# A fused two-layer kernel: value transposes, maxima split, one output transpose and one routing rank moved in the step plan of its second attention

## The chip, the cores and the metric

The kernel runs on one core of one Trainium2 chip. The metric is the time of one execution on the device, in microseconds (us). The kernel before takes 600.01 us, the median of three runs (599.88 to 600.53).

## The reference, cut to what matters

Input `x` has 8 sequences of 256 tokens of width 128. Four stages follow each other, each with a residual sum and a layer norm: an attention with a second-order feature map, a feed-forward stage with two routed experts, a causal softmax attention (16 heads of width 8, rotary embedding), and a mixture of 8 experts with top-2 routing. The change touches only the third stage and what is woven into it of the fourth:

```python
q, k = _rope(q, k)
att = jnp.einsum('bhtd,bhsd->bhts', q, k) / math.sqrt(DH)
w = jax.nn.softmax(att + mask, axis=-1)
y = jnp.einsum('bhts,bhsd->bhtd', w, v)
x = _layernorm(x + y @ W_o)
topk_scores, topk_idx = jax.lax.top_k(x @ Wg.T, 2)
```

## The kernel before, in words

Everything is float32 in effect. The third stage is `attention1`. It treats 8 batches (sequences) of 16 heads, so 128 heads, one head per step `g` of a plan that all engines walk through in the same order; each engine has its own loop `for g in range(FIRST, LAST)`, with `if` tests that say which work falls on which step, and semaphores between the engines. Steps 0 to 127 are the heads; from step 104 on the cut of the causal mask goes from GpSimd (L1546) to VectorE (L1695); from step 130 on the expert tiles of the fourth stage run, one per step.

A head passes through these stations. TensorE computes the scores twice: once in the orientation that gives each query's maximum (lines 1865, 1867, 1871, 1877, for head `g + 23`), once transposed for the exponential (1869 and 1875, for head `g`). VectorE reduces the first to three maxima per row (1652, semaphore `max_done`); ScalarE exponentiates the second (1602, `e_ready`). TensorE may write scores of head `h` only when the maxima of head `h - 2` are reduced, and the transposed scores of head `g` only when the exponential of head `g - 2` is done (of `g - 4` from step 108 on). At even steps TensorE does its scores first and then the rest, at odd steps the rest first and then the scores (`scores` and `rest`, with `prepare` for projections), so scores come in pairs, an odd head and the even one behind it, and what stands between two pairs is the rest of an even step followed by that of the odd step.

Four heads make a quad `q`. At step 4q+6 TensorE multiplies its weights with the values (1904, "the value products"); at step 4q+7 ScalarE, behind that step's exponential, copies the result out (1608, `yq_ready`); at step 4q+9 (`TQ = 6`) TensorE transposes the copy, two 128x128 transposes (1913, "the value transposes"); at step 4q+10 VectorE divides by the denominators (1674, 1679, "the spread"). Per batch, with b the batch, at step 16b+30 and so on (`Z_AT`) TensorE transposes the normalized values again (1920, "z", into the bank `TR`), ScalarE copies them (1612), three steps later (`OUT_AT`) TensorE multiplies with the output matrix (1927, "o", into the bank `PJ`), VectorE adds the residual one step on (1685) and takes the norm's statistics two steps on (523, 527, 530), GpSimd computes the scale (1559 to 1562), and ScalarE applies it three steps on (1621), ahead of the exponential of the step after.

The maxima of a batch are joined and split into a rounded part and a rest on VectorE (1656, 1657, 1663, 1667, "the split") at step 16b-6 (`MAX - 2`), transposed by TensorE at step 16b-4 (1888, "m"), copied by ScalarE (1595) and laid by a DMA into the rows of the queries. Queries and keys of the next batches are prepared beside this: x transposed (856), projected (73 to 75) at steps that are 9 and 13 mod 16, rotated on VectorE a step later (891, 892), summed on GpSimd (900), rounded on ScalarE (907) ahead of an exponential, and stacked by DMAs of SyncE.

Of the fourth stage, per batch a transpose (964, "turn"), the gate's product (985) and its copy (991); per group of batches top-2 on VectorE and a rank by matmuls on TensorE (1050 to 1059), whose result VectorE reads one step on (1076, `rk_read`), then indirect DMAs of GpSimd (1138). The banks `TR` and `PJ` are shared: `use_order` writes down the order of their uses, and `bank_free` makes TensorE wait, before each use, for whoever reads the use before.

## Time and profile before

| | us |
|---|---|
| median of 3 runs | 600.01 |
| the profiled execution | 600.49 |
| its span, first to last instruction | 598.8 |
| attention1, its head steps (window 318 to 481) | 163 |
| TensorE busy over the span | 498.6 |
| VectorE busy over the span | 380.3 |
| GpSimd busy over the span | 287.1 |
| ScalarE busy over the span | 281.4 |

The span is what the rows below are counted in; 1.7 us of the profiled execution lie around it. A busy TensorE is not a TensorE at its peak, and no engine is busy all the time: the stage is a weave of four engines that wait for each other, so the chain of waits says more than the shares.

### The profile page before, as it was taken

Reading aid. Unit: us, or ns where it says so; the run is one execution under the profiler, and the core shown is the slowest. Engines: PE = TensorE matmul, PEld = TensorE weight load, DVE = VectorE, ACT = ScalarE, POOL = GpSimd, SP = SyncE. Lnnn points to the kernel's source line nnn. Section 1 sums busy time; section 2 is a strip of 40 time slices with the busy share of each in tenths; the row PEclk is TensorE's granted clock in tenths of the full one; section 3 lists DMA queues with packets and bytes.
Section 4 is the critical chain, followed back from the end, with each engine's and each line's share of the span. In section 5 each row is a group of like instructions: output and inputs, shape, how many; then the busy total and the mean of one; then the engine's idle time right before and its main releaser. Section 6 shows DMA issues by size and latency. Waiting matters only on the chain.

```text
span 598.8 us, 11916 instructions
## 1 busy us (share of the span) xinstructions
PE 498.6 (83%) x3946; PEld 370.6 (62%) x3946; DVE 380.3 (64%) x1133; ACT 281.4 (47%) x675; POOL 287.1 (48%) x387
## 2 busy tenths in 40 slices
PE   4799999999988779999978998888886887849840
PEld 3566677677666659989955666556554565637630
DVE  2468867877875563465465676687685857626536
ACT  3576655755752122222005555645554455426533
POOL 2165445545442161636473455556846444465440
PEclk9699999999997899999995899999996579879985
DMA  5971322222200279300222122211301111112225
GB/s 191 315 254 74 139 89 94 101 108 94 84 1 1 66 293 381 134 1 2 71 79 66 39 61 71 76 51 44 99 4 39 37 46 55 53 55 76 70 59 187
DMA packets 38117, 56.25 MB, mean 94 GB/s; under 512 B 6201, under 2 KB 21305, under 8 KB 37673
## 3 DMA queue, kind: packets, MB, share of 16 engines
q1 hardware_dynamic: 35208, 49.74, 25.3%
q0 software_dynamic: 2272, 4.69, 2.3%
q10 hardware_dynamic: 576, 1.05, 0.5%
q8 instruction: 33, 0.54, 0.4%
q14 instruction: 28, 0.22, 0.1%
HBM read 15.12 MB, written 14.52 MB: 50 GB/s over the span
## 4 chain that ended last, share of the span: by engine, by line
PE 46%; DVE 21%; POOL 10%; issue 10%; ACT 6%; DMA 4%; SPq 2%; another core or an unknown queue 1%; POOLq 0%; ACTq 0%; DVEq 0%
PE f_O L815 7%; PE a_MI L499 5%; POOL f_parts L1306 4%; DVE a_UA L380 4%; PE a_Y L451 4%; PE a_S L1867 2%; PE a_PJ L73 2%; PE a_S L437 2%; DVE a_rr L371 2%; PE a_YP L1904 2%; ACT a_UA L287 2%; PE f_H L73 2%; PE f_H L74 1%; PE f_H L75 1%; DVE a_m L1652 1%
## 5 line engine op out<-in xcount | busy, mean ns | idle before, releaser
L240 POOL TENSOR_TENSOR a_Y<-a_Y 128x256 f32<-128x256 f32 x64 | 59.5, 933 | 96.3 <-ACT a_Y L279 96.3
L380 DVE SCALAR_TENSOR_TENSOR a_UA<-a_UA,a_mask 128x768 f32<-128x768 f32 x64 | 68.2, 1074 | 27.2 <-ACT a_UA L287 26.7
L1652 DVE TENSOR_REDUCE a_m<-a_S 128x3 f32<-128x384 f32 x117 | 62.2, 551 | 32.1 <-PE a_S L1871 23.7
L287 ACT ACTIVATE a_UA<-a_S,a_one 128x768 f32<-128x768 f32 x64 | 57.7, 901 | 45.3 <-PE a_S L438 45.1
L1602 ACT ACTIVATE f_w<-a_ST 128x384 f32<-128x384 f32 x118 | 56.2, 490 | 41.5 <-PE a_ST L1875 35.4
L1546 POOL TENSOR_SCALAR_AFFINE_SELECT f_w<-f_w 128x256 f32<-128x256 f32 x104 | 41.8, 409 | 48.5 <-ACT f_w L1602 47.6
L451 PE MATMUL a_Y<-a_UA,a_V 128*64 128x256 f32 (+1 forms) x512 | 58.3, 351 | 0.0
L1306 POOL DMA_INDIRECT f_parts<-f_w,a_aim x39 | 37.4, 959 | 29.9 <-DVE f_w L1298 21.4
L815 PEld LDWEIGHTS f_O<-w,f_hid 128*128 128x128 f32 x384 | 48.4, 191 | 3.2
L815 PE MATMUL f_O<-w,f_hid 128*128 128x128 f32 x384 | 48.6, 275 | 0.0
L721 ACT ACTIVATE f_hid<-f_H,b 128x512 f32<-128x512 f32 x24 | 16.5, 687 | 56.9 <-PE f_H L75 56.9
L451 PEld LDWEIGHTS a_Y<-a_UA,a_V 128*64 128x64 f32 x512 | 32.1, 141 | 15.5 <-issue 1.5
L1869 PE MATMUL a_ST<-a_q,a_k 64*128 64x256 f32 x118 | 41.7, 391 | 0.0
L1867 PE MATMUL a_S<-a_k,a_q 64*128 64x256 f32 x105 | 36.0, 377 | 3.2 <-DVE a_m L1652 2.2
L761 DVE TENSOR_SCALAR f_hid<-f_H,b 128x512 f32<-128x512 f32 x24 | 17.7, 747 | 28.6 <-PE f_H L75 28.5
L499 PE MATMUL a_MI<-a_wog,a_YN 128*128 128x128 f32 x256 | 32.1, 286 | 1.9 <-DVE a_YN L357 1.9
L499 PEld LDWEIGHTS a_MI<-a_wog,a_YN 128*128 128x128 f32 x256 | 30.8, 200 | 3.0 <-DVE a_YN L357 3.0
L1904 PE MATMUL a_YP<-f_w,a_V 128*32 128x128 f32 (+1 forms) x512 | 31.8, 372 | 0.4 <-DVE f_w L1695 0.4
L1209 ACT ACTIVATE w_h<-a_ST 128x128 fp32r<-128x128 f32 x39 | 10.8, 278 | 43.5 <-PE a_ST L1202 22.8
L437 PE MATMUL a_S<-a_q,a_k 64*128 64x256 f32 x128 | 25.9, 398 | 5.2 <-DMA a_k<-a_c_l 5.2
L1867 PEld LDWEIGHTS a_S<-a_k,a_q 64*128 64x128 f32 x105 | 20.0, 191 | 15.5 <-issue 7.6
L1214 DVE TENSOR_TENSOR w_h<-a_ST,w_h 128x128 fp32r<-128x128 f32 x39 | 11.3, 289 | 27.3 <-ACT w_h L1209 17.9
(347 smaller groups left out, 1407.5 us busy)
## 6 DMA issues: line engine op xcount, KB each, us to landing
f_rows<-f_w SPq DMA_DIRECT2D x1, 8580.0 KB, 25.9
a_q<-a_c_h SPq DMA_DIRECT2D x16, 256.0 KB, 2.5
a_q<-a_c_l SPq DMA_DIRECT2D x16, 256.0 KB, 2.6
a_k<-a_c_h SPq DMA_DIRECT2D x16, 256.0 KB, 2.6
a_k<-a_c_l SPq DMA_DIRECT2D x16, 256.0 KB, 2.7
a_V<-f_rows SPq DMA_DIRECT2D x39, 65.0 KB
f_w<-in_f_w SPq DMA_DIRECT2D x1, 2048.0 KB, 8.5
a_q<-a_c_h SPq DMA_DIRECT2D x16, 128.0 KB
```

The source lines that it names most:

```text
L240: pool.tensor_tensor(Y2[:, v % 2, j, :], Y[:, v % 2, j, :], Y[:, v % 2, j, :], ALU.mult).then_inc(y2_ready, 1)
L287: act.activation(UA[:, j % 4, :, :], S[j % 2][:, :, 0:SW], ACT.Square, bias=one_col[:, 0:1], scale=0.25).then_inc(sq_done, 1)
L380: dve.scalar_tensor_tensor(UA[:, j % 4, :, :], UA[:, j % 4, :, :], 1.0, mask[:, None, :].to_broadcast([P, 2, SW]), ALU.add, ALU.mult).then ...
L451: i = pe.matmul(YP[j % 2][64 * par:64 * par + 64, t * P:L], V[:, v % 2, t, h * E0:(h + 1) * E0], UA[:, j % 4, par, cols], start=(t == 0), ...
L499: i = pe.matmul(MI[:, t * D:(t + 1) * D], YN[:, k, t * P:(t + 1) * P], w_og[:, k, :], start=(k == 0), stop=(k == NPAIR - 1))
L815: k = pe.matmul(O[i % 2][:, t * D:(t + 1) * D], hid[:, i % 2, c, t * P:(t + 1) * P], w2[:, c, :], start=(c == 0), stop=(c == NC - 1))
L1306: pool.indirect_dma_start(mem["parts"][:, :], bass.IndirectOffsetOnAxis(mem["aim"][:, slot:slot + 1], 0), mem["ys"][:, slot, :], None).the ...
L1546: pool.affine_select(out=v, in_=v, compare_op=ALU.is_ge, fill=0.0, base=0, pattern=[[0, 2], [1, P]], channel_multiplier=-1).then_inc(p_rea ...
L1602: act.activation(PT[:, g % 8, :], st_bank(g)[:, 0:SW], ACT.Exp, scale=D1 ** -0.5).then_inc(e_ready, 1)
L1652: dve.tensor_reduce(m3[:, b % 2, h % H1, :], s_bank(h)[:, 0:SW].rearrange("p (a n) -> p a n", a=3), AX.X, ALU.max).then_inc(max_done, 1)
L1867: pe.matmul(S[h % 2][:, 0:L], sq[:, P:L], sk[:, 0:L], start=not odd, stop=False, skip_group_check=True)
L1904: i = pe.matmul(YP[32 * i4:32 * i4 + 32, t * P:L], V1[:, b % 4, t, hg % H1, :], PT[:, hg % 8, cols], start=(t == 0), stop=(t == 1), skip_g ...
```

## The change

Five edits, all to when something happens in the plan of `attention1`; no instruction is added or dropped. The value transposes of quads 0 to 26 go from step 4q+9 to 4q+10 on TensorE, and their spread from 4q+10 to 4q+11 on VectorE; quads 27 to 31 stay. The split of the maxima goes from step 16b-6 to 16b-7. z of the seventh batch (b = 6) goes from step 120 to 122, and its o from 124 to 125. The rank of the first group (step 67) goes from bank `PJ` to bank `TR`.

```diff
--- before.py
+++ after.py
@@ -1415,9 +1415,9 @@
         EARLY = 2
         FIRST_V = -14
         MAX = 4
-        AV, TQ = 3, 6
-        Z_AT = (30, 46, 62, 78, 94, 110, 120, 134)
-        OUT_AT = (33, 49, 65, 81, 97, 113, 124, 136)
+        AV = 3
+        Z_AT = (30, 46, 62, 78, 94, 110, 122, 134)
+        OUT_AT = (33, 49, 65, 81, 97, 113, 125, 136)
 
         TURN = (40, 56, 72, 88, 104, 119, 130, 140)
         GATE = (43, 59, 75, 91, 107, 122, 132, 142)
@@ -1446,7 +1446,7 @@
         DVE_ZERO = 104
 
         def rank_bank(n):
-            return TR if n in (1, 2, 4) else PJ
+            return PJ if n in (3, 5) else TR
 
         def turn_bank(b):
             return PJ if b == 5 else TR
@@ -1485,6 +1485,12 @@
 
         def turned_at(g, lag):
             return step_in(Z_AT, g - lag)
+
+        def spread_at(g, lag=0):
+            first, rest = quad_at(g - lag, 7), quad_at(g - lag, 6)
+            if first is not None and first < NH // 4 - 5:
+                return first
+            return rest if rest is not None and rest >= NH // 4 - 5 else None
 
         def out_at(g, lag):
             return step_in(OUT_AT, g - lag)
@@ -1650,8 +1656,8 @@
                     if b >= 2 and h % H1 == 0:
                         dve.wait_ge(mm_ready, 2 * (b - 1))
                     dve.tensor_reduce(m3[:, b % 2, h % H1, :], s_bank(h)[:, 0:SW].rearrange("p (a n) -> p a n", a=3), AX.X, ALU.max).then_inc(max_done, 1)
-                if maxima_at(g, MAX - 2) is not None:
-                    b = maxima_at(g, MAX - 2)
+                if maxima_at(g, MAX - 3) is not None:
+                    b = maxima_at(g, MAX - 3)
                     dve.wait_ge(max_done, (b + 1) * H1)
                     dve.tensor_tensor(mm[:, 1, :], m3[:, b % 2, :, 0], m3[:, b % 2, :, 1], ALU.max).then_inc(mm_ready, 1)
                     dve.tensor_copy(mm[:, 0, :], m3[:, b % 2, :, 2]).then_inc(mm_ready, 1)
@@ -1666,7 +1672,7 @@
                     for t in range(2):
                         i = dve.tensor_tensor(mx[:, t, :, 1, :], by_pair[:, t], mx[:, t, :, 0, :].bitcast(F32), ALU.subtract)
                     i.then_inc(mx_ready, 1)
-                q = quad_at(g, TQ + 1)
+                q = spread_at(g, 1)
                 if q is not None:
                     b, qq = divmod(q, 4)
                     dve.wait_ge(yt_ready, q + 1)
@@ -1904,7 +1910,7 @@
                             i = pe.matmul(YP[32 * i4:32 * i4 + 32, t * P:L], V1[:, b % 4, t, hg % H1, :], PT[:, hg % 8, cols],
                                           start=(t == 0), stop=(t == 1), skip_group_check=True)
                     i.then_inc(y_ready, 1)
-                q = quad_at(g, TQ)
+                q = spread_at(g)
                 if q is not None:
                     pe.wait_ge(yq_ready, q + 1)
                     if q >= 1:
```

## Rows read from the trace of the kernel before

**Rows 1.** Waits in 320:530, TensorE: who <- for whom: us in total, times, longest us.

```profile
PE a_MI L1913 <- ACT w L1608: 12.0, 16, 2.5
...
PE a_TR L1888 <- DVE a_mx L1667: 2.0, 5, 0.5
```

**Rows 2.** Chain of waits, steps 35 to 43: start us, us, engine, tile, line.

```profile
364.81 0.40 DVE a_stats L523 x2
...
367.35 0.48 ACT XR L1621
...
372.28 0.40 DVE w L891
...
373.44 0.73 POOL w L900
```

**Rows 3.** Timeline, TensorE, steps 17 and 21: start, us, line, [idle before <-releaser].

```profile
344.12 0.44 PE L1913 MATMUL a_MI<-ident,w 128*128 128x128 f32 x2 [0.84 <-ACT w L1608]
...
347.75 0.44 PE L1913 MATMUL a_MI<-ident,w 128*128 128x128 f32 x2 [0.23 <-ACT w L1608]
```

**Rows 4.** Timeline, TensorE, step 41: transposes, and the odd scores behind them.

```profile
370.89 0.38 PE L1913 MATMUL a_MI<-ident,w 128*128 128x128 f32 x2
371.11 0.27 PE L1865 MATMUL a_S<-mask_b,ident_b 128*128 128x256 bf16 x1
```

**Rows 5.** Timeline, TensorE and ScalarE, step 33: transposes, o, and z's copy.

```profile
361.22 0.68 PE L1927 MATMUL a_PJ<-a_wo,w 128*128 128x128 f32 x4
...
360.69 0.39 ACT L1612 ACTIVATE w<-a_TR 128x256 f32<-128x256 f32 x1
```

**Rows 6.** Timeline, VectorE, step 34: the spread and the residual behind it.

```profile
363.36 0.20 DVE L1674 RECIPROCAL a_rden<-a_MI 128x8 f32<-128x8 f32 x1
...
363.80 0.41 DVE L1685 TENSOR_TENSOR RES<-a_PJ,XR 128x256 f32<-128x256 f32 x1
```

**Rows 7.** Timeline, VectorE, steps 106 and 10: the split, free and beside GpSimd's sum.

```profile
448.57 0.17 DVE L1656 TENSOR_TENSOR a_mm<-a_m 128x16 f32<-128x16 f32 x1
...
449.35 0.20 DVE L1674 RECIPROCAL a_rden<-a_MI 128x8 f32<-128x8 f32 x1
...
337.47 0.73 POOL L900 TENSOR_TENSOR w<-w 128x256 f32<-128x256 f32 x1
...
337.71 0.52 DVE L1656 TENSOR_TENSOR a_mm<-a_m 128x16 f32<-128x16 f32 x1
```

**Rows 8.** Timeline, TensorE, VectorE, GpSimd, steps 41 to 43: rotation, gate, mask cut, sum.

```profile
372.26 0.42 DVE L891 TENSOR_TENSOR w<-a_PJ,rope 128x256 f32<-128x256 f32 x1
...
373.06 0.61 PE L985 MATMUL a_PJ<-f_wg,w 128*128 128x8 f32 x4
...
373.04 0.41 POOL L1546 TENSOR_SCALAR_AFFINE_SELECT f_w<-f_w 128x256 f32<-128x256 f32 x1 [0.25 <-DVE w L892]
```

**Rows 9.** Timeline, TensorE and VectorE, steps 67 to 69: the first rank and its reader.

```profile
403.59 0.19 PE L1050 MATMUL a_PJ<-a_r_sel,a_r_before_b 128*128 128x32 bf16 x1 [0.73 <-DVE RES L1685]
...
404.63 0.38 PE L856 MATMUL a_TR<-ident,XR 128*128 128x128 f32 x2
...
406.19 0.18 DVE L1076 TENSOR_TENSOR b<-a_PJ,a_r_first 128x32 f32<-128x32 f32 x1
```

**Rows 10.** Timeline, TensorE, steps 113 and 120 to 124.

```profile
458.30 0.69 PE L1913 MATMUL a_MI<-ident,w 128*128 128x128 f32 x2 [2.50 <-ACT w L1608]
...
468.86 0.66 PE L1920 MATMUL a_TR<-ident,w 128*128 128x128 f32 x2 [1.09 <-issue]
...
470.73 1.51 PE L1904 MATMUL a_YP<-f_w,a_V 128*32 128x256 f32 x16 [0.16 <-DVE f_w L1695]
...
473.74 1.22 PE L1927 MATMUL a_PJ<-a_wo,w 128*128 128x128 f32 x4
```

**Rows 11.** Timeline, ScalarE, step 123: the copy that the transposes of step 125 need.

```profile
474.23 0.38 ACT L1608 ACTIVATE w<-a_YP 128x256 f32<-128x256 f32 x1
```

**Rows 12.** Windows: stretch and length, busy us (instructions) by engine, granted clock, DMA share, GB/s.

```profile
453.00:481.00 28.00, 22.33 (x167) 13.76 (x165) 20.36 (x108) 13.73 (x34) 13.16 (x17) 0.50 0.12 37
```

## The prediction, made before the changed kernel was run

> **What bounds the kernel now.** I read the waits of TensorE first, then the chain of waits, then the timeline step by step. The waits [rows 1] show the idle time that the change aims at: 12.0 us in 16 waits of TensorE in front of the value transposes, each for ScalarE's copy, and 2.0 us in 5 waits in front of m, each for the split. Taken at its word that is 14 us. The chain [rows 2] says how little of it is a bound. In every batch with a norm it runs over VectorE's maxima, the statistics (L523) and ScalarE's scaling (L1621) at steps 35 to 37, and then over the rotations (L891) and GpSimd's sum (L900) at steps 42 and 43. So in a steady batch VectorE's order of work ends last, and two of the five edits put work in front of exactly these links.
>
> **The size of the moved pieces.** Without a wait, the two value transposes take TensorE 371.11 - 370.89 = 0.22 us [rows 4]. Spread ahead of the residual takes VectorE 363.80 - 363.36 = 0.44 us [rows 6]. The split takes 449.35 - 448.57 = 0.78 us when nothing disturbs it [rows 7]. No moved step issues a DMA: m stays where it is, so the DMA of its rows and SyncE's queue are unchanged; on GpSimd only the three scale operations of the seventh batch come one step later, with no send of that step behind them.
>
> **Part 1, steps 9 to 31, no norm yet.** The transposes leave steps 9, 13, 25 and 29 with no wait before them: 0.22 us each comes free, 0.88. Where they enter, at 10, 14, 26 and 30, VectorE or the rotation behind it is later, so they cost nothing there; uncovered they cost 0.22 each. At steps 17 and 21 a wait of 0.84 and 0.23 goes too [rows 3]. The even scores behind them still need the exponential that ScalarE does behind the same copy, so of 1.06 and 0.45 I take 0.34 and 0.35 (bounds 0 and the whole), less 0.22 each at 18 and 22: -0.25 together. The split, moved ahead of the rotation, delays the maxima of step 10 by 0.78, and the scores of step 12 wait for them; m's wait goes: +0.06 per batch, two batches. Sum: -0.88 - 0.25 + 0.12 = -1.0 us.
>
> **Part 2, three batches, steps 33 to 80.** At step 33 the transposes' wait is worth almost nothing: o behind them needs z's copy, which ends at 360.69 + 0.39 = 361.08, and o started at 361.22 [rows 5]. That gives 0.14. At step 34 the transposes come between value products and scores, +0.22. At step 35 the spread now stands in front of the statistics, +0.44 (before, it stood in front of the residual, and behind the residual VectorE met the next scores with no time lost). Statistics, scale, ScalarE's scaling and the exponential of step 37 move by -0.14 + 0.22 + 0.44 = +0.52; the wait of step 37 and the entry at 38 lie beside that. Step 41 gives 0.22. Then the split stands between the maxima of step 41 and the rotations, which start at once behind them, and the gate's product at 373.06 is already released by the rotation [rows 8]: +0.78. GpSimd gets part of it back, because the mask cut of 0.41 that stood before its sum [rows 8] is then done earlier, but TensorE behind the gate does not; I take +0.51 (bounds 0.37 and 0.78). Step 45 gives 0.22, and the entry at 46 is covered by the sum on GpSimd. Per batch 0.52 - 0.22 + 0.51 - 0.22 = +0.6, twice +1.2.
>
> In the third of them the rank comes in. Its wait of 0.73 for the residual goes [rows 9], so the statistics come at 0.52 - 0.73 = -0.2. But the transposes of x at step 69, at 404.63, now use the rank's bank, and their new wait lasts until VectorE has read it, 406.19 + 0.18 = 406.4 [rows 9], or 406.2 with the shift. That is 1.6 later for x; less the 0.45 that stood behind it and is gone, about +1.1 for the scores of step 69; the transposes at 70 add 0.2; the waits that stood behind (estimated as 1.1 us in three places up to step 72) take it up. Left +0.2 (bounds -0.2 and +1.3). Then -0.22 at 73 and +0.47 for the split, with GpSimd's sends behind it: +0.45. Part 2: 1.2 + 0.45 = +1.65 us.
>
> **Parts 3 and 4.** Steps 81 to 96 have no rotation behind the split. GpSimd's sends end last ahead of the norm, so +0.15 there; the exits at 89 and 93 give 0.45 and 0.36, the entries at 90 and 94 take 0.22 each, o at 97 gives 0.14: -0.4. Steps 97 to 108: +0.52 for the norm again, -0.45 at 105, +0.1 for the entry at 106: +0.2.
>
> **Part 5, steps 109 to 113.** The largest wait, 2.50 us at 458.30 [rows 10], is for the copy behind an exponential that came late; o behind it needs the next copy of ScalarE, so only the transposes' own time goes, 0.69 at half clock less its overlap, 0.45. What that gives VectorE, the spread at step 115 takes back before the value products of step 122 (470.73, which wait for VectorE's mask cut [rows 10]); I keep -0.45 for the part of it that may last (bounds -2.5 and +0.4).
>
> **Part 6, z of the seventh batch.** z waited 1.09 us at 468.86 [rows 10]. That wait covers nothing late: behind it the value products still waited for VectorE. So the wait is slack, and z (0.66, some 0.5 without overlap) lies in it. At step 122 z stands behind the value products, on the path: +0.5. Before, o (1.22 at half clock) followed at 473.74 in the time in which ScalarE made the copy that ends at 474.23 + 0.38 = 474.61 [rows 10, 11]. At step 125 o comes behind the transposes of that copy, and TensorE has nothing in the meantime: about +1.0 (bounds 0 and 1.22). I take +1.5 for both; from below the bound is -1.09, if the value products come earlier.
>
> **Sum.** -1.0 + 1.65 - 0.4 + 0.2 - 0.45 + 1.5 = +1.5 us. What comes behind step 130 is a chain through the same engines and moves as a whole. The profiled execution took 600.49 us (span 598.8, 1.7 around it) and becomes 602.0; it lies 0.5 above the median of the three runs, 600.01, which becomes **601.5 us**.
>
> **The Trainium skill at the split.** The split's first operation took 0.17 us alone and 0.52 beside GpSimd's sum, and ended at 338.23 where the sum ended at 338.20 [rows 7]. The Trainium skill ("SBUF — State Buffer", Who interferes with whom) says that a VectorE instruction with two SBUF inputs and a GpSimd instruction that reads SBUF lock each other out of a shared port for the whole instruction; the trace agrees. By this rule the split, moved ahead of the rotations, no longer meets the sum, and costs 0.78; without it, it would cost 1.1 and the sum would be about 1 us larger.
>
> **Rivals.**
>
> *The transposes' wait is the bound (faster).* If VectorE has slack at steps 35 and 42, so that spread and split lie in its idle time, the +0.44 and +0.51 fall out of Part 2 and each batch gives about -0.4, with m's wait of 0.4 on top: -0.8, the third -1.5. Then -1.0 - 3.1 - 0.5 - 0.35 - 0.45 = -5.4, and with half of Part 6 some -4.6 of 600.01: 595.4; with all of it 596.1. I count this case at about 596.5, as the rotations do start at once behind the maxima [rows 8]. For it: 14 us of waits [rows 1]. Against it: the chain [rows 2]. It decides at step 42, once TensorE reaches the gate later than the rotations are done.
>
> *Nothing to be told.* Gains and losses of 1 to 1.5 us are each uncertain by half; if Part 6 is hidden, the sum is 0.0 and the time 600.0. I put it at 600.2.
>
> *The clock.* TensorE ran at the lower of its two levels, 1.2 GHz, through 453 to 481 [rows 12]; it fell there after value transposes had waited, at the end of the heads' maxima. About 11 us of the path in that stretch is TensorE's work. If fewer waits keep 2.4 GHz some steps longer, 3 to 4 us come free: 597.5. If the denser and then emptier order drops it earlier, as much is lost: 604.5. The Trainium skill ("TensorE: Matmul & The Clock Gate", What's actually happening) says that the lower level is the default and activity lifts it; by that the side on which this falls follows from TensorE's idle time, which the change hardly lowers in that stretch.
>
> **How the numbers follow.** Two times this kernel differ measurably from about 0.2%, 1.2 us. The forecast 601.5 gets 0.46 (its own range 600.4 to 603.2; a sixth of it within 1.2 us), the faster rival 0.28, the even one 0.18 (all within), the clock 0.08, half on each side. Slower: 0.38 + 0.04 + a little of the even case = 0.43; within: 0.26; faster: 0.28 + 0.03 = 0.31. The range takes in the middle of the faster rival and the upper bounds of the rank, the split and z: 596.4 to 603.4.
>
> **What would show it.** In the profile after: TensorE's waits for L1608 in front of L1913 nearly gone, down from 12.0, with the steady batch still as long; scores (L1867, L1869) or the gate (L985) waiting for VectorE or ScalarE instead; L523 starting 0.5 us later behind o; L891 0.8 us behind the maxima; L856 at step 69 waiting for L1076; o of the seventh batch waiting for L1612. Wrong would be: the time from o of one batch to o of the next shorter by over 0.3 us; L1913 still waiting; the stretch from step 120 to 127 no longer than before; a clock stretch that differs by more than a few us.

## The result

The changed kernel is slower: 609.5 us (median of 10 runs, 604.79 to 613.38) against 599.94 us for the kernel before (10 runs, 598.18 to 600.93). The medians lie 9.6 us apart. The ratio is 1.0167, 95% interval 1.0137 to 1.0198; it follows the means, which lie 10.0 us apart. The forecast was 601.5 us, with a range up to 603.4. Its sign holds, its size is six times too small, and the measured time lies outside the range.

The profiled execution took 608.42 us (span 606.7), beside 600.49 (span 598.8) of before. In the changed kernel every line behind the edit stands six lower than before: L1658 is the maxima (before L1652), L1662 the split's first operation, L1873 an even step's score product, L1919 the value transposes (before L1913), L1933 o.

First the waits of TensorE from 320 to 530 us in the changed kernel, in the columns of [rows 1]:

```profile
PE a_S L1873 <- DVE a_m L1658: 6.5, 10, 1.1
PE a_PJ L1933 <- ACT w L1618: 4.9, 5, 1.7
...
PE a_MI L1919 <- ACT w L1614: 3.6, 3, 1.9
...
PE a_TR L856 <- DVE b L1076: 2.1, 1, 2.1
PE a_PJ L985 <- DVE w L892: 1.9, 3, 0.8
```

The edit did what it says. The transposes' wait for ScalarE's copy fell from 12.0 us in 16 places [rows 1] to 3.6 in 3, and the split's wait of 2.0 is gone from the list. In their place stand waits for the maxima (6.5), for z's copy in front of o (4.9), for the rank's reader in front of x (2.1), and for the rotation in front of the gate (1.9). TensorE still waits, now mostly for VectorE.

The chain of waits through steps 35 to 38 of the changed kernel (start us, us, what) shows what stands before the first of these:

```profile
364.62 0.56 DVE a_m L1658
365.18 0.12 DVE a_rden L1680
365.33 0.29 DVE w L1685 x2
365.61 0.40 DVE a_stats L523 x2
...
366.32 0.17 DVE a_var L530
366.49 0.47 DVE a_m L1658
367.00 0.58 PE a_S L1873
```

The spread (L1680, L1685) is now a link of the chain. It stands between a maxima operation and the norm's statistics, and all three hold up the maxima for which the next scores wait. Before, the chain had no spread in it [rows 2].

The timeline of the changed kernel at the three places that the prediction named:

```profile
336.21 0.17 DVE L1662 TENSOR_TENSOR a_mm<-a_m 128x16 f32<-128x16 f32 x1
...
367.00 0.58 PE L1873 MATMUL a_S<-a_k,a_q 64*128 64x256 f32 x1 [1.07 <-DVE a_m L1658]
...
373.62 0.17 DVE L1662 TENSOR_TENSOR a_mm<-a_m 128x16 f32<-128x16 f32 x1
...
374.46 0.42 DVE L891 TENSOR_TENSOR w<-a_PJ,rope 128x256 f32<-128x256 f32 x1
...
375.26 0.61 PE L985 MATMUL a_PJ<-f_wg,w 128*128 128x8 f32 x4 [0.55 <-DVE w L892]
...
411.40 0.69 PE L856 MATMUL a_TR<-ident,XR 128*128 128x128 f32 x2 [2.08 <-DVE b L1076]
```

Step 38 waits 1.07 us for the maxima. At step 42 the split begins 0.84 us before the rotation (373.62 to 374.46), and the gate's product, which had no wait [rows 8], has one of 0.55. The transposes of x at step 69 wait 2.08 us for the rank's reader [rows 9].

Last the clock. From 333 to 452 us the kernel before ran at the higher level throughout (columns as in [rows 12]):

```profile
333.00:452.00 119.00, 102.86 (x1131) 69.47 (x1123) 87.95 (x332) 67.36 (x188) 70.61 (x145) 1.00 0.21 55
```

and the changed kernel did not:

```profile
333.00:452.00 119.00, 102.70 (x1063) 70.65 (x1052) 79.90 (x293) 62.72 (x172) 65.28 (x135) 0.93 0.21 54
453.00:481.00 28.00, 20.89 (x181) 13.00 (x182) 21.24 (x109) 14.09 (x38) 16.74 (x23) 0.73 0.10 31
```

It fell to 1.2 GHz in four places there (at 367, 398, 411 and 435 us), while the later stretch, at 0.50 before [rows 12], got faster: 0.73.

A fall there does not need the change. One kernel of the experiments below, the kernel before with products of no use at step 117, has the old order of work up to that step, and its clock was low from 423 to 433 us in the profiled execution:

```profile
333.00:452.00 119.00, 105.54 (x1111) 70.99 (x1110) 86.24 (x322) 65.76 (x181) 68.81 (x143) 0.95 0.21 54
```

Its steps 80 to 93 took 2.8 us longer than the same steps in the trace of the kernel before. The kernel with the rank's bank alone, also in the old order there, lost 2.7. So the 1.00 of the kernel before belongs to one execution, and a lag against that trace can hold such a difference.

The table gives, for a profiled execution, how much later than in the kernel before the scores of a step end (each from the starts of its own span, in us). It is worked out from the ends of the last score product of each step.

| step | 8 | 31 | 41 | 45 | 57 | 65 | 73 | 81 | 97 | 109 | 117 | 127 | span |
|---|---|---|---|---|---|---|---|---|---|---|---|---|---|
| the change | -0.2 | +0.2 | +1.4 | +1.8 | +2.3 | +5.1 | +6.3 | +7.3 | +9.1 | +8.2 | +9.1 | +9.7 | +7.9 |
| transposes alone | 0.0 | -0.4 | -0.1 | -0.4 | +0.1 | +0.1 | +0.9 | +1.5 | +4.8 | +4.4 | +3.5 | +2.3 | +0.8 |
| split alone | -0.4 | +0.3 | +0.3 | +0.8 | +0.8 | +1.4 | +1.4 | +3.1 | +3.2 | +2.4 | +1.9 | -2.1 | -2.3 |
| three groups of four | -0.6 | -1.2 | -1.6 | -1.8 | -2.0 | -2.0 | -1.5 | -1.5 | -1.1 | -2.8 | -1.9 | -1.9 | -3.2 |
| the fourth alone | +0.9 | +1.2 | +1.9 | +1.9 | +2.6 | +3.3 | +4.0 | +4.0 | +5.5 | +7.7 | +6.5 | +5.8 | +6.6 |

(The lower four rows belong to the experiments below.) The ends at steps 112 to 117 are less sure than the others (see the last section). The time of one execution varies by several us from run to run, so the last columns of a row are worth less than the medians; the steps up to 60 repeat to 0.1 us where the clock does not fall, while the lag that grows between 81 and 97 comes with a fall of the clock in several rows.

### The profile page after: what moved, and what is told of

Same layout as the page of the kernel before. It is cut to its first block, busy times and chain, and to the rows that moved or that the text cites. A ratio compares the mean times of both kernels' runs of the same rounds, so it can differ in the third digit from the quotient of the medians.

```text
span 606.7 us, 11916 instructions
## 1 busy us (share of the span) xinstructions
PE 504.0 (83%) x3946; PEld 376.5 (62%) x3946; DVE 379.7 (63%) x1133; ACT 281.7 (46%) x675; POOL 286.3 (47%) x387
## 4 chain that ended last, share of the span: by engine, by line
PE 51%; DVE 23%; issue 9%; POOL 6%; ACT 5%; DMA 4%; SPq 2%; another core or an unknown queue 0%; POOLq 0%; ACTq 0%; DVEq 0%
PE f_O L815 7%; PE a_MI L499 5%; DVE a_UA L380 5%; POOL f_parts L1306 4%; PE a_Y L451 4%; PE a_S L1873 3%; PE a_YP L1910 3%; PE a_PJ L73 2%; PE a_S L437 2%; ACT a_UA L287 2%; DVE a_rr L371 2%; DVE a_m L1658 2%; PE f_H L73 2%; PE f_H L74 1%; PE f_H L75 1%
## 5 line engine op out<-in xcount | busy, mean ns | idle before, releaser
L1658 DVE TENSOR_REDUCE a_m<-a_S 128x3 f32<-128x384 f32 x117 | 63.3, 551 | 45.7 <-PE a_S L1877 36.1
L1873 PE MATMUL a_S<-a_k,a_q 64*128 64x256 f32 x105 | 38.0, 394 | 9.7 <-DVE a_m L1658 6.5
L1875 PE MATMUL a_ST<-a_q,a_k 64*128 64x256 f32 x118 | 43.9, 405 | 0.8 <-DMA a_q<-a_mT 0.4
L1873 PEld LDWEIGHTS a_S<-a_k,a_q 64*128 64x128 f32 x105 | 21.1, 201 | 22.4 <-issue 10.9
L1881 PE MATMUL a_ST<-a_q,a_k 64*128 64x128 f32 x118 | 27.6, 236 | 0.0
```

The lines of the kernel that those rows point to most:

```text
L1658: dve.tensor_reduce(m3[:, b % 2, h % H1, :], s_bank(h)[:, 0:SW].rearrange("p (a n) -> p a n", a=3), AX.X, ALU.max).then_inc(max_done, 1)
L1873: pe.matmul(S[h % 2][:, 0:L], sq[:, P:L], sk[:, 0:L], start=not odd, stop=False, skip_group_check=True)
L1875: pe.matmul(st_bank(g)[:, 0:L], kk[:, 0:P], qq[:, 0:L], start=True, stop=True)
```

## The experiments

### The four parts, each alone

Each of these is the kernel before with one part of the change.

```diff
# transposes alone: q = quad_at(g, TQ) -> spread_at(g), and the same for the spread
# split alone:
-                if maxima_at(g, MAX - 2) is not None:
+                if maxima_at(g, MAX - 3) is not None:
# rank's bank alone:
-            return TR if n in (1, 2, 4) else PJ
+            return PJ if n in (3, 5) else TR
# z alone:
-        Z_AT = (30, 46, 62, 78, 94, 110, 120, 134)
+        Z_AT = (30, 46, 62, 78, 94, 110, 122, 134)
-        OUT_AT = (33, 49, 65, 81, 97, 113, 124, 136)
+        OUT_AT = (33, 49, 65, 81, 97, 113, 125, 136)
```

**Transposes.** Expected: 

> The value transposes a step later, the rest as before. Theory A (the clock): a step without transposes stands ahead of the maxima's wait, TensorE idles there, and its granted clock falls to 0.5 in places between 340 and 452 us where it was 1.0 before; 604 to 608 us. Theory B (order on VectorE alone: the spread and the statistics go ahead of the maxima at the norm's steps, 0.5 us per batch as the prediction had it): 600.5 to 602 us, clock before 452 us unchanged.

**Split.** Expected: 

> The split of the maxima a step earlier, the rest as before. Theory A: it makes the gate's step late by some 0.5 us per batch and adds no wait long enough for the clock; 600.5 to 602 us. Theory C (the split is what costs, since it takes its time on VectorE beside GpSimd's sum ahead of the gate's reader): 604 us or more.

**Rank's bank.** Expected: 

> The first group's ranks in the other bank, the rest as before. Theory A: the wait of 0.73 us for the rank's bank goes and the x transposes behind it wait some 1.6 to 2.1 us instead, once; 600 to 602 us, the larger part if the clock falls behind that wait at 404 to 410 us. Theory B: 600.2 us, no difference to be told.

**z.** Expected: 

> z of the seventh batch two steps on and its output one step on, the rest as before. Theory A: nothing here touches the first 500 us, so at most the 1.5 us of the prediction: 600 to 601.5 us, possibly a gain, since the tail of the changed kernel gave back 1.7 us. Theory D (the late stage carries the loss): 603 us or more.

Measured on one chip, against 598.41 us of before: transposes 602.7 us, ratio 1.0058 (1.0024 to 1.0092); split 601.16, 1.0041 (1.0015 to 1.0068); rank's bank 598.37, 0.9985 (0.9959 to 1.0011); z 598.78, 1.0007 (0.9979 to 1.0036). So transposes and split lose, and the bank and z can't be told from no change. The transposes' 602.7 us lies between the two ranges that were expected, 600.5 to 602 for the order on VectorE alone and 604 to 608 with the clock.

The timeline of TensorE with the transposes alone shows the wait of step 38 in full, with the clock still high:

```profile
366.27 0.38 PE L1873 MATMUL a_S<-a_k,a_q 64*128 64x256 f32 x1 [1.08 <-DVE a_m L1658]
```

It has two causes. TensorE arrives 0.47 us earlier, since the transposes of group 7 (groups of four heads, counted from 0) have left step 37, and the maxima come late, behind the spread of group 6. Only the second costs time: the scores of step 31 end 0.39 us earlier than before, those of step 38 0.07 later, +0.46 us from one norm. The clock then fell in this execution too, at 402, 423, 430 and 450 us, and between steps 81 and 97 the lag grew by 3.2 us. The two kernels with the old order there lost 2.8 and 2.7 us in the same steps, so most of the 3.2 is not shown to come from the transposes.

The split alone gives the gate a wait that it did not have (timeline of TensorE, step 43):

```profile
374.17 0.61 PE L985 MATMUL a_PJ<-f_wg,w 128*128 128x8 f32 x4 [0.93 <-DVE w L892]
...
376.24 0.39 PE L73 MATMUL a_PJ<-a_xh,a_wqk_h 128*128 128x256 f32 x1 [0.30 <-ACT b L991]
```

Step 43 ends 0.85 us later for it, and step 45 gives 0.26 back: +0.59 a batch. The return comes by way of GpSimd. The projection of step 45 (L73) waits for ScalarE, which works behind GpSimd's sum, and that sum (timeline of GpSimd) starts 0.84 us later than the one at 373.41 of the kernel before. This execution was already 0.26 late, so the split moved the sum by 0.58:

```profile
373.30 0.42 POOL L1546 TENSOR_SCALAR_AFFINE_SELECT f_w<-f_w 128x256 f32<-128x256 f32 x1 [0.25 <-ACT f_w L1602]
374.25 0.72 POOL L900 TENSOR_TENSOR w<-w 128x256 f32<-128x256 f32 x1 [0.53 <-DVE w L891]
```

The mask cut that stood directly ahead of the sum [rows 8] is done while the rotation is awaited. At steps 12 and 28, where no norm is near, the maxima that TensorE needs next stand behind the split: the scores end 0.92 us later, the next step gives 0.56 back, and +0.36 is left each time.

The rank's bank alone moved the wait as foretold, 1.64 us at step 69 in place of 0.73 at 67 (timeline of TensorE):

```profile
406.84 0.58 PE L856 MATMUL a_TR<-ident,XR 128*128 128x128 f32 x2 [1.64 <-DVE b L1076]
```

In this trace that is +0.7 us at step 73, a fall of the clock at 407 us included; in the median of twelve runs it can't be told from nothing.

The traces show z where the medians can't. In all eight kernels with z moved, the lag grows by 0.83 us at step 125, where o stands behind the transposes. It grows by 0.4 to 0.55 at step 123, behind z. Over steps 119 to 127 z costs 1.15 us between the two kernels that differ in it alone (transposes and z against transposes, both below), and as much between the change and the change with z back. That is 0.2% of the time, less than any interval here can tell, and behind step 127 the executions differ by several us.

### Which groups of transposes lose

Groups 6, 10, 14 and so on (4b+2) have their spread at the step of the norm's statistics if they are moved. The first kernel moves all groups but those, the second moves only those, and the third is the changed kernel with those back at their old step.

```diff
+        def moved(q):
+            return q < NH // 4 - 5 and q % 4 != 2      # the second: q % 4 == 2
+
+        def spread_at(g, lag=0):
+            late, soon = quad_at(g - lag, 7), quad_at(g - lag, 6)
+            if late is not None and moved(late):
+                return late
+            return soon if soon is not None and not moved(soon) else None
```

**Three groups of four.** Expected: 

> The value transposes a step later but for the groups whose spread would then meet the norm's statistics on VectorE (group numbers 4b+2: steps 33, 49, ...), the rest as before. Theory A: the loss of the moved transposes sits in those groups alone (wait of 1.07 us for maxima at steps 38, 54, 70, 86, 102 and the clock's falls behind it), so here nothing of it is left and some 0.2 us a batch is won at the later steps: 597 to 599 us against 598.4 to 600 of before. Theory E (it is a step of transposes more or less on TensorE, wherever): about half to three quarters of the first experiment's 0.6% stay, 601 us or more.

**The fourth group alone.** Expected: 

> The value transposes a step later for the groups 4b+2 alone, the rest as before. Theory A: the whole loss of the first experiment is here, and a little more, since the gains of the other groups are missing: 601.5 to 604 us (ratio 1.004 to 1.009). Theory E: a quarter of it, 599 to 600 us. At step 37 the seventh group's transposes stay where they were, so the wait at step 38 is to be about 0.6 us and not 1.07.

**The changed kernel with that group back.** Expected: 

> The changed kernel with those same groups (4b+2) back at their old step. Theory A: it gets back more than half of the 9.5 us: 601 to 604.5 us. Theory F (the split with the rank's bank carries most): 606 us or more.

Measured against 600.2 us of before: 598.68 us, ratio 0.9969 (0.9941 to 0.9996); 604.73, 1.0072 (1.0035 to 1.0108); 603.04, 1.0042 (1.0011 to 1.0073). One group in four carries the whole loss of the transposes, and the other three gain. Inside the changed kernel that group is worth 1.0167 - 1.0042 = 1.25%, three quarters of the 1.67% (two chips, each against its own runs of before). What is left, 1.0042, is what the split costs alone; the 0.3% that the other three groups gain by themselves does not show in it, though its interval allows for it.

The waits of TensorE from 320 to 530 us in the kernel with three groups moved:

```profile
PE a_MI L1922 <- ACT w L1617: 10.0, 7, 3.9
...
PE a_S L1876 <- DVE a_m L1661: 4.5, 9, 0.6
...
PE a_MI L1922 <- DVE w L1688: 2.2, 3, 0.7
```

It waits nearly as long for ScalarE's copy as the kernel before did, 10.0 us against 12.0, and is faster than that kernel and than the changed one. The total of a wait did not tell its worth here.

The fourth group alone, timeline of TensorE at steps 37 and 38:

```profile
366.82 0.41 PE L1922 MATMUL a_MI<-ident,w 128*128 128x128 f32 x2 [0.52 <-DVE w L1688]
...
368.07 0.38 PE L1876 MATMUL a_S<-a_k,a_q 64*128 64x256 f32 x1 [0.35 <-DVE a_m L1661]
```

Two waits for VectorE appear, the first because group 7's transposes now need group 6's late spread; the second is 0.35 us, where about 0.6 was expected. Steps 33 to 38 lose 0.69 us, steps 49 to 54 0.71, 65 to 70 0.67, 97 to 102 0.70, and 81 to 86, with a fall of the clock, 1.66: 4.4 us in all, where the ratio says 0.0072 x 600.2 = 4.3. That the two agree is partly luck: without the fall the waits make some 3.5 us, and two further stretches with a low clock (at 403 and 451 us) are not in the sum.

### Is it the waits, or the clock behind them?

The table and the clock rows suggested a second cause: a wait of a microsecond costs not only itself, but also the stretch at 1.2 GHz that follows. The traces of the parts put numbers to it. Counted from step 8, the change lags by 0.5 us at step 36, 1.5 at 41, 3.3 at 60 and 5.2 at 66; transposes alone and split alone together come to 0.35, 0.6, 2.3 and 2.0. So in this execution the fall at 367 us cost 0.8 us more than the waits, and the one at 398 us another 2.3; the parts had no fall in these steps.

The test leaves each wait and fills it with products of no use. The diff shows the wait for the maxima; the expectations name the other places.

```diff
+                    if g % 16 == 6 and 38 <= g <= 102:
+                        pe.wait_ge(res_ready, (g - 38) // 16 + 1)
+                        for _ in range(8):
+                            pe.matmul(PJ[:, 0:256], mem["ident_b"][:, :], mem["mask_b"][:, 0:256], start=True, stop=True)
                     pe.wait_ge(max_done, h - 1)
```

**The changed kernel, filled at the maxima's wait and at the gate.** Expected: 

> The changed kernel with matrix products of no use (written to a bank that is free then) in the two waits: eight ahead of the wait for the maxima at steps 38, 54, 70, 86, 102, four ahead of the gate's products of the first five batches; every wait of the change stays. Theory A (the clock carries what the waits don't): the granted clock stays at 1.0 through more of 340 to 452 us and 3 us or more come back: 602 to 607 us. Theory B (waits alone): the products cost a little, 609 to 611 us.

**The changed kernel, filled at the maxima's wait and at step 69, not at the gate.** Expected: 

> The changed kernel with products of no use where it waits longest, and none at the gate: eight of 0.11 us in the wait of 1.07 us at steps 38, 54, 70, 86, 102, sixteen in the wait of 2.08 us at step 69. Every wait of the change stays. If the clock's falls before 453 us carry 3 us or more of the 9.6, the ratio falls to 1.008 to 1.012 (1.0139 with the gate's products, which cost 0.35 us a gate); if they carry next to nothing, it stays at 1.014 to 1.018.

**The fourth group alone, filled.** Expected: 

> The kernel with the transposes of the groups 4b+2 alone a step later, and in its waits products of no use: four of 0.11 us in the wait of 0.52 us ahead of the transposes at steps 37, 53, 85, 101, three in the wait of 0.35 us for the maxima at steps 38, 54, ... Its waits stay, some 0.7 us a batch, 3.5 us in all; only TensorE's idling goes. If the clock's falls between 400 and 452 us are part of its loss (1.0072 without the products), the ratio comes to 1.003 to 1.006; if not, it stays at 1.007 or goes above.

Measured: 1.0139 (1.0095 to 1.0182), 1.0163 (1.0121 to 1.0206), 1.0064 (1.0032 to 1.0095), against 1.0167, 1.0167 and 1.0072 without the products. The filling itself worked. In the first of them the eight products cover the wait whole (timeline of TensorE, step 38):

```profile
365.46 1.05 PE L1855 MATMUL a_PJ<-mask_b,ident_b 128*128 128x256 bf16 x8
366.60 0.38 PE L1877 MATMUL a_S<-a_k,a_q 64*128 64x256 f32 x1
```

Here the falls at 367 and 398 us did not come (two at 404 and 411 us did). Against the changed kernel, and less the 0.4 us by which this execution was ahead from the start, step 41 ended 0.8 us earlier and step 66 2.1 us, though each gate took 0.35 us (four products do not fit into a wait of 0.55). Between steps 66 and 70, in the fall at 404 us, the kernel lost 4.3 us where the change lost 1.5, and the gain was gone. The second kernel leaves the gate alone and fills step 69 too. Windows of that second kernel:

```profile
333.00:452.00 119.00, 106.78 (x1129) 73.64 (x1127) 82.94 (x308) 63.74 (x174) 66.91 (x139) 0.97 0.21 54
453.00:481.00 28.00, 19.48 (x171) 13.00 (x171) 20.52 (x110) 14.02 (x39) 15.50 (x20) 0.78 0.11 34
```

The clock is up from 0.93 to 0.97 and from 0.73 to 0.78. The mean clock of a whole run is 0.910 on average over its six runs (0.902 over the twelve of the changed kernel, 0.911 for before), and yet the ratio is the same.

The traces and the ratios do not say the same here. In its profiled execution the scores lag by 5.1 us at step 109 and by 6.2 at step 127, where the change lags by 8.2 and 9.7; less the 0.8 us by which it was ahead from the start, that is a gain of 2.4 to 2.6 us, and it lasts to the end of the heads. But that execution, 604.5 us, is the fastest of its six (median 607.48). The stretch in which the lag of its rows moves most, 2.2 us at step 115 and 5.7 at step 117, looks like this (timeline of TensorE and ScalarE):

```profile
463.72 0.48 ACT L1608 ACTIVATE f_w<-a_S 128x384 f32<-128x384 f32 x1
468.36 0.49 ACT L1608 ACTIVATE f_w<-a_S 128x384 f32<-128x384 f32 x1 [4.16 <-remote]
...
469.18 0.69 PE L1927 MATMUL a_MI<-ident,w 128*128 128x128 f32 x2 [4.35 <-ACT w L1614]
```

ScalarE stood still for 4.16 us. By these rows the scores for its next exponential were there for the last 3.5 of them, as their product ended at 464.8. The semaphore events of the same trace say otherwise: TensorE's signal for those scores comes at 468.34, and ScalarE starts 0.02 us later. So TensorE's signal is what was late; whether its products were too, and the ends in the rows are too early, the trace does not say. The 2.2 at step 115 can't be taken for a gain.

So the ratios do not bear out that the clock carries the loss: the mean clock was back at that of before, and the ratio stayed. They do not rule it out either. Both ratios are uncertain, so up to 0.56%, some 3 us, can have come back. The twelve runs of the change, from 604.79 us at 0.916 to 613.38 at 0.888, would put a rise of 0.008 at 2.5 us, an estimate. The third kernel, 1.0064 against 1.0072, can't be told from its unfilled one. How much of the loss the clock carries is not shown.

### Do the parts make each other worse?

The four parts alone add up to 1.0091, and the change is 1.0167. Five kernels look for a pair that is dear together. Each diff is one of the four above, applied to the other kernel.

**The changed kernel, split back.** Expected: 

> The changed kernel with the split of the maxima back at its old step (transposes, rank's bank and z stay changed). If the parts add up (1.0058, 0.9985, 1.0007): 1.005, and the split then is worth 1.2% inside the changed kernel against 0.4% alone. If the parts make each other worse by other pairs (transposes with the rank's bank): 1.009 or more.

**The changed kernel, rank's bank back.** Expected: 

> The changed kernel with the first group's ranks back in their old bank (transposes, split and z stay changed). If the bank and the moved transposes make each other worse (together 1.0123 with z, apart 1.0058 and 0.9985), this gets back 0.5% or more: 1.007 to 1.012, the wait of 2.08 us at step 69 gone and one of 0.73 us at 67 back. If the bank is worth as little here as alone, 1.015 or more.

**The changed kernel, z back.** Expected: 

> The changed kernel with z and output of the seventh batch back at steps 120 and 124 (transposes, split and rank's bank stay changed). The parts alone add up to 1.0091 and the change is 1.0167; the kernels with z changed and transposes moved all lie 0.4 to 0.7% above their sums. If it is z that is dear where the stage ahead of it is late, this comes to 1.007 to 1.011; if z is worth as little here as alone (1.0007), 1.015 to 1.018.

**Transposes and z.** Expected: 

> The moved transposes and z of the seventh batch two steps on, the rest as before. Sum of the two alone: 1.0065. With the pair dear together: 1.010 to 1.014.

**Transposes alone, again.** Expected: 

> The moved transposes alone once more, beside the other two on one chip: 1.0058 was measured, with an interval of 1.0024 to 1.0092. If that was low by chance, and there is no pair that is dear together, it comes to 1.008 or more, and v2 beside it is no more than 0.2% above it.

Measured: split back 1.0123 (1.0084 to 1.0162), rank's bank back 1.018 (1.0134 to 1.0226), z back 1.0175 (1.0141 to 1.0209). So inside the change the split costs 0.44%, as alone, and rank's bank and z can't be told from nothing there either (each such difference is uncertain by about 0.5%). Transposes and z gave 1.0106 (1.0069 to 1.0143), and the transposes alone, on the same chip, 1.0102 (1.0059 to 1.0145): z adds nothing that the ratios can tell. The two measurements of the transposes, 1.0058 and 1.0102, have intervals that overlap, so neither is shown to be off. With 1.0102 the sum is 1.0135, within the uncertainty of the 1.0167 (the intervals of the parts reach 0.3 to 0.4% to a side). No pair is shown. Whether the last 0.3% is chance or a small interplay stays open.

### Towards a faster kernel

Moving the groups 4b and 4b+1 alone drops group 7's move (4b+3) too, which leaves a wait of 0.63 at step 38 and gains nothing there. The second kernel adds eight products of no use at step 117, in the long wait seen above.

```diff
+            return q < NH // 4 - 5 and q % 4 < 2
...
+                    if g == 117:
+                        pe.wait_ge(res_ready, 6)
+                        for _ in range(8):
+                            pe.matmul(PJ[:, 0:256], mem["ident_b"][:, :], mem["mask_b"][:, 0:256], start=True, stop=True)
                     pe.wait_ge(yq_ready, q + 1)
```

**Two groups moved.** Expected: 

> The transposes a step later for the groups 4b and 4b+1 alone (steps 41 and 45 of a batch), all others and the rest as before. The gains of 0.2 us each at those steps stay (1.2 to 2.5 us over six batches), and the wait of 0.63 us for maxima that the three moved groups left at step 38 goes back to 0.17: 0.993 to 0.998, at or below the three groups' 0.9969. If the seventh group's move was what gained, it comes out at 1.0.

**The same, filled at step 117.** Expected: 

> The same kernel with eight products of no use at step 117, ahead of the transposes that wait there for 2 to 4 us. If TensorE's clock, at 0.5 from about 453 to 480 us, then rises sooner, 1 to 3 us come off: 0.990 to 0.995. If the wait is short in this kernel or the clock doesn't move, they cost up to 1.7 us: 0.995 to 1.001.

**The kernel before, filled at step 117.** Expected: 

> The kernel before with the eight products of no use at step 117 alone. If they carry most of what they gave in the kernel with two moved groups (0.9973 to 0.9926), 0.994 to 0.997; if they gain only where the moved groups shift the stage, 0.999 or more.

Measured: two groups 596.46 us against 598.53, ratio 0.9973 (0.9947 to 0.9998); with the products 593.18, 0.9926 (0.99 to 0.9953); the products alone on the kernel before 598.09 against 597.83, 1.0012 (0.9985 to 1.0038). The second beats both kernels of this case. In its timeline the products lie in the wait, and the transposes behind them wait only 0.50, where they waited 3.95 without:

```profile
461.96 1.46 PE L1921 MATMUL a_PJ<-mask_b,ident_b 128*128 128x256 bf16 x8
463.93 0.44 PE L1926 MATMUL a_MI<-ident,w 128*128 128x128 f32 x2 [0.50 <-ACT w L1617]
```

The window of the steps behind it in that kernel:

```profile
464.00:481.00 17.00, 12.32 (x113) 7.89 (x113) 13.35 (x73) 10.69 (x28) 6.94 (x9) 0.80 0.12 33
```

Without the products (two groups moved, not filled) the same window has a lower clock:

```profile
464.00:481.00 17.00, 14.96 (x112) 9.11 (x112) 13.92 (x75) 10.54 (x26) 5.98 (x8) 0.60 0.12 33
```

These rows show the wait filled (in steps where the ends of TensorE's products are not sure, see the last section) and the clock higher, but not the gain: the profiled execution with the products took 597.21 us and the one without 596.22. The gain stands in the ratios alone, 0.9926 against 0.9973. The same products do nothing that can be told on the kernel before, where the long wait comes at step 113 [rows 10]. That the gain hangs on where that wait falls would fit, and was not tested.

## Why the prediction was wrong

**The bound.** Right: it read from the chain that VectorE's order ends last, and that 14 us of waits are not a gain. The runs show it most plainly in the kernel that keeps 10.0 us of those waits and is faster.

**Part 1, steps 9 to 31: -1.0 us.** Measured +0.4 between steps 8 and 31. Two terms were mis-sized, one for each edit. The transposes that enter at steps 10, 14, 26 and 30 were taken as covered. They are not: with the transposes alone the odd scores behind them end 0.22 to 0.26 later (steps 11, 15, 27, 31), and only some of that is taken up, so the part gave -0.4 and not -1.1. The split was put at +0.06 a batch and measured +0.36, since the scores of step 12, which wait for maxima behind it, end 0.92 later and the step behind gives back only 0.56.

**Part 2, the norm: +0.52.** Right in size: +0.46 with all transposes moved, +0.69 for the group 4b+2 alone. The cause was right too, the spread ahead of the statistics, but not the wait that ends last: it is TensorE's for the maxima behind the statistics (1.08 us at step 38), and not ScalarE's scaling and the exponential of step 37. This term was then offset by 0.22 at each exit, with the entry at 46 taken as covered. It is not: the scores of step 47 end 0.22 later again. From step 38 to 54 the moved transposes cost 0.26 us, not 0.08. Three groups of four do give a gain (0.9969, -1.9 us over the whole kernel), less than the fourth costs (4.3 us).

**Part 2, the gate: +0.51.** Right in mechanism and nearly in size: with the split alone +0.85 at step 43, of which 0.26 comes back at step 45, +0.59 in all. The prediction had 0.78 with 0.27 given back by GpSimd's earlier mask cut, and the trace shows that way: GpSimd's sum moved by 0.58.

**Part 2, the rank: about +1.1 at step 69, +0.2 left.** The wait is there, 2.08 us, or 1.64 with the bank alone, which left +0.7 at step 73, inside the bounds of the term. The ratios can't tell it from nothing, alone or inside the change.

**Parts 3 and 4: -0.4 and +0.2.** In the profile of the change the lag grows by 1.8 from step 81 to 97 and falls by 0.9 to 109. Part 3 took the norm there at +0.15, since GpSimd's sends were to end last ahead of it; the group 4b+2 alone loses 1.66 there, a fall of the clock included, and the old order can lose 2.8 us in these steps as well, so the traces don't settle these two parts.

**Part 5: -0.45.** The lag moves by -0.75 between steps 109 and 113. With z alone, which changes nothing in these steps, it moves by -1.36, and the ends of TensorE's products are not sure in these steps (see the last section), so this is no confirmation.

**Part 6, z: +1.5.** The ratios don't show it: z alone gives 1.0007 (0.9979 to 1.0036), z back inside the change 1.0175 against 1.0167, and transposes with z 1.0106 against 1.0102 without. But 1.5 us is 0.25%, less than they can tell. The traces show +0.83 for o (put at +1.0), some +0.5 for z at step 122 (put at +0.5), and 1.15 us over steps 119 to 127. The term was near, and whether it lasts to the end of the kernel is not shown.

**The sum.** Regrouped by edit, the prediction had the transposes at -1.8 us (-1.13 in part 1, +0.16 and -0.02 in part 2, -0.55, +0.17, -0.45), the split at +1.8 and z at +1.5. Measured: transposes +3.5 and +6.1 (two chips), split +2.5, z and bank not to be told from nothing. The step that failed is the price of the transposes: its small gains were booked at the whole 0.22 us with the entries at steps 10, 14, 26, 30 and 46 free, where each of these costs 0.22 to 0.26 in the scores behind it, and so a loss was forecast as a gain. By the traces the parts come to 5.4 us, an estimate: steps 8 to 31 +0.4, the transposes in five batches +0.26 each, the gate in three +0.6 each, the rank's bank +0.7, z +1.2. That the forecast had the right sign is in part luck: it came from the split and z, and not from the transposes, which carry most of the loss. Some 4 of the 9.6 us are left. In the profile of the change two falls of the clock cost 0.8 and 2.3 us beyond the waits, but the filled kernels do not bear out that this holds for the median, and it stays open.

**The clock as a rival.** It was priced for 453 to 481 us only, at 0.08. There the clock went the other way, from 0.50 to 0.73. That it could fall between 333 and 452 us, where it had been 1.00, was not thought of. The Trainium skill ("TensorE: Matmul & The Clock Gate", What's actually happening) says that the low level is the default and activity lifts it. The fall at 367 us, at the wait of 1.07 us, and its absence in the execution with that wait filled would agree; but the transposes alone kept the clock through the same wait, so one execution of each does not show it. What the falls cost the median is another matter, as the filled kernels show.

**The port at the split.** The prediction took 0.78 us for the split, away from GpSimd's sum, and not 1.1. Its first operation took 0.17 us at 336.21 and at 373.62, against the 0.52 beside the sum [rows 7]. The Trainium skill ("SBUF — State Buffer", Who interferes with whom) says that operations with two inputs in SBUF and a GpSimd instruction that reads SBUF lock each other out, and the trace agrees: the operation was long beside the sum and short away from it. At step 42 the comparison is less plain. In the kernel before the first operation took 0.17 us there too, just ahead of the sum, and it was the copy behind it that took 0.71 beside the sum (timeline of VectorE and GpSimd):

```profile
373.39 0.17 DVE L1656 TENSOR_TENSOR a_mm<-a_m 128x16 f32<-128x16 f32 x1
373.48 0.71 DVE L1657 COPY a_mm<-a_m 128x16 f32<-128x16 f32 x1
...
373.41 0.75 POOL L900 TENSOR_TENSOR w<-w 128x256 f32<-128x256 f32 x1
```

In the changed kernel that copy takes 0.17 and the rotation starts 0.84 us behind the start of the split, close to the 0.78.

**The range.** It took the bounds of single terms and let gains and losses cancel. Several of its small gains had the same assumption behind them, that an entry is covered, and fell together.

## What to carry to other kernels

Where a step is moved back to remove an engine's wait, look at what its consumer then stands in front of: here a spread of 0.44 us ahead of the norm's statistics, in one group of four, turned a gain of 0.3% into a loss. Move those instances that have a free place and leave the others, as the pattern has a period longer than the edit. A gain booked several times on one assumption is one uncertain number, and the range has to carry it as one.

## What the runs showed of the hardware

**Short waits and the clock.** TensorE's granted clock fell to 1.2 GHz between 333 and 452 us with no long wait there: with the transposes alone it fell four times, and the longest wait in that stretch was 1.6 us. With the old order it fell for 10 us at 423, where the longest wait was 1.24. The places differ: the change fell at 367 us, at its wait of 1.07, and the transposes alone had the same wait there and kept the clock. Over the twelve runs of the changed kernel the time goes with the mean clock, from 604.79 us at 0.916 to 613.38 at 0.888. Raising the clock with useless products brought no gain that the ratios can tell.

**A standstill between steps 111 and 117.** In every profiled execution ScalarE is idle there, the longest time for 2.1 to 4.2 us (4.16 in the row above; 3.1 in the kernel before, where the transposes at 458.30 [rows 10] waited 2.50 for it). By the rows its scores lie ready for 0.5 to 3.5 us of that time. The semaphore events show who is late: in all twenty traces TensorE's signal for the scores comes 0.02 to 0.03 us before ScalarE starts, and so up to 3.5 us behind the end that the rows give for the product. Over all heads of a trace that last distance is 0.02 to 0.04 us in the median. So ScalarE starts as soon as it is told, and it is TensorE, or its signal, that is held up. The ends of TensorE's products in the rows are not sure in these steps. What holds it stays open. It blurs the comparison of the steps around it; a lead or lag from ahead of it was mostly still there behind it.
